# Four masked copies of the queries, as two products on the vector engine instead of four on GpSimd

**Profile.** One profiled execution on the slowest core, in us unless ns is written; L12 is line 12 of the kernel. 1 busy time (PEld: TensorE's weight loads), 2 busy tenths in 40 slices (PEclk: granted clock), 3 DMA queues, 4 the chain that ended last, 5 costly groups with the idle time before them and its releaser, 6 DMA issues.

```text
span 1501.6 us, 26868 instructions
## 1 busy us (share of the span) xinstructions
PE 1086.7 (72%) x10351; PEld 892.4 (59%) x10351; DVE 877.4 (58%) x2342; ACT 527.1 (35%) x1125; POOL 463.5 (31%) x599
## 2 busy tenths in 40 slices
PE   3726733998978988495676488499899899897561
PEld 2615512866668666395565377377677686785451
DVE  5685778684767675133685111385777675767611
ACT  2233523273523535131220255125245245244020
POOL 2021021052722464203315500484251340531214
PEclk9656555898969989598775599799899998898576
DMA  9000000000000000373000388200000000011053
GB/s 307 32 15 1 21 15 7 2 15 1 2 3 17 14 1 2 112 264 119 29 8 29 130 269 262 74 19 26 1 2 9 1 2 8 1 44 71 16 151 86
DMA packets 66285, 82.14 MB, mean 55 GB/s; under 512 B 17704, under 2 KB 53232, under 8 KB 65904
## 3 DMA queue, kind: packets, MB, share of 16 engines
q1 hardware_dynamic: 62064, 72.02, 15.3%
q0 software_dynamic: 4096, 8.40, 1.8%
HBM read 65.06 MB, written 15.34 MB: 54 GB/s over the span
## 4 chain that ended last, share of the span: by engine, by line
PE 51%; DVE 25%; POOL 9%; DMA 7%; issue 5%; ACT 3%; SPq 0%; DVEq 0%; POOLq 0%; ACTq 0%
PE psum L568 42%; PE psum L572 9%; DMA region_a<-e_dram 5%; DVE stats L1553 2%; POOL sorted_dram L2579 1%; POOL sorted_dram L2637 1%; POOL region_a L2641 1%; DVE mx L1974 1%; DVE region_b L1553 1%; DVE soft L1971 1%; POOL soft L2514 1%; DVE mv L1557 1%; DVE region_a L1563 1%; POOL region_a L2514 1%; DVE region_b L1872 1%
## 5 line engine op out<-in xcount | busy, mean ns | idle before, releaser
L568 PE MATMUL psum<-xnT,wd 128*128 128x256 f32 x600 | 156.5, 416 | 1.6 <-DVE t_a L2166 1.6
L568 PEld LDWEIGHTS psum<-xnT,wd 128*128 128x128 f32 x600 | 121.6, 210 | 21.1 <-DVE t_a L2166 2.0
L2446 POOL TENSOR_TENSOR veps<-mv,eps 128x2 f32<-128x2 f32 (+1 forms) x52 | 10.9, 209 | 371.6 <-DVE mv L1557 371.3
L572 PE MATMUL psum<-consts,xn 128*128 128x128 f32 x88 | 26.1, 403 | 132.2 <-DVE xn L1563 124.7
L568 PE MATMUL psum<-region_b,region_a 128*128 128x128 f32 (+1 forms) x696 | 93.3, 293 | 16.4 <-DMA region_a<-e_dram 15.2
L2556 POOL TENSOR_TENSOR region_b<-t_a,t_b 128x256 f32<-128x256 f32 x128 | 92.3, 728 | 39.8 <-DVE t_b L2166 33.2
L1207 ACT ACTIVATE probsT<-psum 128x512 f32<-128x512 f32 (+1 forms) x134 | 71.7, 559 | 93.5 <-PE psum L572 88.1
L572 PE MATMUL psum<-consts,soft 128*128 128x128 f32 (+1 forms) x432 | 70.8, 293 | 45.2 <-DVE soft L1778 19.7
L572 PEld LDWEIGHTS psum<-consts,xn 128*128 128x128 f32 x88 | 14.9, 169 | 142.6 <-issue 132.2
L568 PEld LDWEIGHTS psum<-region_b,region_a 128*128 128x128 f32 (+1 forms) x696 | 83.5, 202 | 26.7 <-DMA region_a<-e_dram 22.6
L1203 ACT ACTIVATE soft<-soft 128x512 f32<-128x512 f32 (+1 forms) x110 | 66.7, 607 | 78.6 <-POOL soft L2514 53.9
(11 more groups left out here) (449 smaller groups left out, 2770.6 us busy)
## 6 DMA issues: line engine op xcount, KB each, us to landing
region_a<-e_dram SPq DMA_DIRECT2D x39, 514.0 KB, 4.7
region_a<-e_dram SPq DMA_DIRECT2D x19, 768.0 KB, 5.9
wd<-wd_dram SPq DMA_DIRECT2D x1, 4582.0 KB, 24.5
region_b<-e_dram SPq DMA_DIRECT2D x1, 4096.0 KB, 12.0
y_sorted_dram<-region_b SPq DMA_DIRECT2D x58, 64.0 KB, 4.5
region_b<-sorted_dram SPq DMA_DIRECT2D x13, 256.0 KB, 3.2
sorted_dram<-hpad SPq DMA_DIRECT2D x1, 3072.0 KB, 13.2
region_c<-sorted_dram SPq DMA_DIRECT2D x12, 256.0 KB, 3.4
```

What stands on the lines that cost most here:

```text
L568: return nc.tensor.matmul(o, l, r, start=start, stop=stop)
L572: return nc.tensor.transpose(o, i, ident[0:n, 0:n])
```

**Starting point.**

- median of 3 runs: 1507.6 us (1504.82 to 1508.98)
- the profiled execution: 1503.38 us
- its span in the profile: 1501.6 us
- busy: PE, DVE, ACT, POOL: 1086.7, 877.4, 527.1, 463.5 us
- mean granted clock of TensorE: 0.812 of full speed
- POOL's masked copies (L2505 and L2507): 32, of 0.92 us each (median)
- first start of L2505, of its last: 371.8 us, 557.2 us

**Reference program.**

```python
h = layernorm(x); h = conv(h)                  # causal, three taps, each channel by itself
q, k, v = split(h @ attn_w, 3)                 # (32, 64, 128) each
q = q * cos + rotate_half(q) * sin
k = k * cos + rotate_half(k) * sin
scores = einsum('bqhd,bkhd->bhqk', q, k) / sqrt(8)
p = softmax(where(causal, scores, -1e30))
y = einsum('bhqk,bkhd->bqhd', p, v) @ proj_w
```

**Patch.** DVE makes the copies right behind the sum of the rotation, stream by stream, and before it moves that stream's values: one product writes the first three copies (128 partitions by 768 columns), one the fourth (256 columns). Both read the 256 columns of rotated queries and a table of masks, repeated through strides of zero. DVE waits for its own sum first. POOL's function and its call go, and a pause takes the place of its step. The counts of the semaphore that TensorE waits on stay as they were.

```diff
@@ program_d1, DVE
                 own.did(V.tensor_tensor(W.t_a[:, 0:2, :], W.t_a[:, 0:2, :], W.t_b[:, 0:2, :], ALU.add), stage("d1", "ready", s))
+                READY = stage("d1", "ready", s)
+                dve.wait_ge(READY.sem, READY.at(g, 0))
+                q, rows = W.t_a[:, 0, :].unsqueeze(1), C["rowgroup_q"]
+                for o, i, n in ((W.grouped3, 0, 3), (W.grouped4[3].unsqueeze(1), 3, 1)):
+                    own.did(V.tensor_tensor(o, bc(q, [P, n, N2]), bc(rows[:, i:i + n].unsqueeze(2), [P, n, N2]), ALU.mult),
+                            stage("d1", "rowgroup", s))
                 values(own, g, t, W, None)
                 yield
@@ program_d, POOL
-                def group_queries():
-                    READY, RG = stage("d1", "ready", s), stage("d1", "rowgroup", s)
-                    pool.wait_ge(READY.sem, READY.at(g, 0))
-                    q, rows = W.t_a[:, 0, :], C["rowgroup_q"]
-                    own.did(G.tensor_scalar(W.grouped4[0], q, rows[:, 0:1], None, ALU.mult), RG)
-                    for i in range(1, 4):
-                        own.did(G.tensor_scalar(W.grouped4[i], q, rows[:, i:i + 1], None, ALU.mult), RG if i == 3 else None)
-
@@
                     norm_of_norm(2)
-                    yield from pause(3)
-                    group_queries()
-                    yield
+                    yield from pause(4)
                     yield from softmax_heads("l1f")
```

**After the run.** The kernel now needs 0.64% more time.

The changed kernel is slower: 1511.83 us in the median of 20 runs, against 1502.3 us in 20 runs of the kernel before. The ratio is 1.0064, with a 95% interval of 1.0051 to 1.0077: 9.6 us, between 7.7 and 11.6. (Three of these 20, with a median of 1507.6 us, were known ahead of the prediction; the other 17 have one of 1501.85, and all 20 reach from 1497.71 to 1509.01.)

What follows compares the result with a forecast made beforehand. The prediction took DVE to bound layer 1's feed-forward attention: 5.5 us of copies against about 1.8 us of slack towards POOL delay each of two rounds by 3.7 us, 7.5 in all, giving 1515.1 us, range 1510.5 to 1520.0.

Steps and rivals of the forecast that it cites:

- slower by over 0.3%: Whole kernel: the outcome given chance 0.81, against 0.13 for within 0.3% and 0.06 for faster by over 0.3%.
- DVE's rotation and score steps form a row without gaps, and the copies lengthen it by their own time: Layer 1's feed-forward attention: copies before DVE's eight score steps move its rotation's end from 555.41 to 560.9 us.
- A stream's two products take 1.39 us: DVE's copies after each rotation sum: 970 ns for 768 columns plus 417 for 256, 5.5 us for four streams.
- way to the other side: DVE's products overlap or are read faster, about 0.9 us a stream: delay 1.8 us per stage, time 1511 us.
- POOL's 14.7 us leave the chain: POOL's sixteen masked copies, 14.7 us, stop delaying its eight subtractions, which still need DVE's maxima.
- the slack between the two rows: DVE's lead on POOL at the last subtraction: about 1.8 us, less than the 5.5 us of copies added.
- TensorE paces the stage behind this point as before: Behind POOL's last subtraction: TensorE's pace is unchanged, so the 3.7 us delay stays, twice, 7.5 us in all.
- a way to more: TensorE's longer waits lower its clock, adding some 3 us; no separate chance given.

**Why the prediction was right, and where it was short.**

The kernel became slower by 9.6 us (7.7 to 11.6) since the copies were moved onto the engine whose own row of work was about to bound the stage: four streams' copies add 5.2 us to DVE's row in each of two rounds, and POOL's row had been only 1.7 us longer than DVE's. The prediction gave 0.81 to slower by over 0.3%, and that came; one of its steps fell short. Point by point:

- *DVE's rotation and score steps form a row without gaps, and the copies lengthen it by their own time.* Right. From the first stream's sum to the last of the first eight exponentials the stage took 23.55 us before and 27.11 after, 3.56 us more (3.7 forecast), and the chain after lies on DVE up to POOL's last subtraction. With the copies made twice on DVE the stage took 32.44 us, and with no copies on any engine 21.80.
- *A stream's two products take 1.39 us.* Each was sized well (958 and 418 ns measured, 970 and 417 forecast), but they overlap at their ends and take 1.30 us in the chain. DVE's way to the first score step grew by 5.2 us, not 5.5. The prediction's way to the other side, 0.9 us a stream, is not what the trace shows. The Trainium skill, page "VectorE: DVE Perf Modes", section "The TRN2 errata — SBUF-src ops pay a fixed extra latency per instruction", gives (N + 151)/0.96 ns for an f32 sum of two tensors; by that formula, an estimate for N = 768 is 957 ns. This trace agrees, with 958 ns for a product of that size.
- *POOL's 14.7 us leave the chain, and bring no more than the slack between the two rows.* Right. POOL waited 28.2 us for DVE's first maximum instead. When the copies were left out altogether, which takes these 14.7 us from POOL without giving DVE anything, the stage became only 1.75 us shorter. That is the slack between the two rows, forecast as 1.8.
- *TensorE paces the stage behind this point as before, so the delay stays, 7.5 us in all.* The delay stayed: the two stages grew by 7.1 us, and from the last of the eight exponentials to DVE's next step in the chain TensorE took 19.2 us before and after. The measured difference is 9.6 us (7.7 to 11.6), so this step was short by about 2 us: it took everything outside the stages as unchanged. In the profiles those parts took 3.2 us longer, among them 1.5 us in 80 equal matmuls, around which TensorE's granted clock was 0.83 in place of 1.00. The prediction had named a lower clock, some 3 us, as a way to more.

Whether these 2 us belong to the change stays open. The same 80 matmuls were as slow in a kernel with no copies on any engine, which was faster than the kernel before by 6.2 us (3.2 to 9.2), so their 1.5 us do not come from the delay. With the copies made twice on DVE the time grew by 18.2 us (12.5 to 24.1) where the stages grew by 17.8. A delay of about the same size put on POOL (a fifth copy per stream, DVE untouched) lengthened the stages by 7.9 us and, as TensorE's granted clock in the stage fell to 0.81, the stretches behind them by 1.0 us each; the time grew by 8.3 us (4.7 to 11.9). No interval here is narrow enough to show or to exclude 2 us. The profiles of these three kernels and of the kernels before and after differ by 5.5 us in the parts that no kernel changed, in no order of delay; the two kernels with copies on DVE are the longest there, and twice the copies are no longer than once.

The absolute time, 1511.83 us, lies 3.3 us below the forecast 1515.1, though the difference came out 2 us larger than forecast, since the median of all 20 runs of the kernel before is 5.3 us below that of the first three, from which the forecast started.

The main cause of the 9.6 us is thus shown for 7.1 of them: four streams' copies on DVE, 5.2 us in each of two rounds, less the 1.7 us by which POOL's row had been the longer one.

**What to carry to other kernels.**

When work is moved off the engine that the chain names, look for the engine that would be named next: add up its own row over the same stretch, with no waits in it, and take the difference as all there is to gain (1.75 us here, not 14.7). The mean busy share hides it: before the change DVE was 58% busy over the span, but 24.2 of 25.1 us from the first product of the rotation to the last of the eight exponentials (stretch; us; busy us and instructions of PE, its loads, DVE, ACT and POOL; granted clock; DMA share; GB/s):

```profile
543.73:568.87 25.14, 22.49 (x204) 15.39 (x202) 24.23 (x41) 11.25 (x24) 22.75 (x25) 1.00 0.00 1
```

The Trainium skill's page "Perfetto Trace Analysis", section "Optimizing Scalar/DVE Operations", says that a saturated DVE may be relieved by moving work to GpSimd, though the shared read port may undo it. This case agrees with the first half: with the copies taken back from POOL, as two faster operations on a DVE that was full, the time grew by 9.6 us.

**What the runs showed of the hardware that was not expected.**

A DVE sum with two SBUF operands (L2039, 128 × 512) took 691 to 693 ns in the kernel after, where POOL has nothing to do at that time. While POOL made its copies, some took longer. The line in the kernel with the fifth copy, and then in the kernel after:

```profile
L2039 DVE TENSOR_TENSOR t_a<-t_a,t_b x4: 691/802/939, 368.9 to 552.5; 128x512 f32<-128x512 f32 x4
```

```profile
L2039 DVE TENSOR_TENSOR t_a<-t_a,t_b x4: 691/692/693, 370.3 to 555.1; 128x512 f32<-128x512 f32 x4
```

In the kernel before the longest was 823 ns, and POOL's copies, 916 ns at the shortest, took up to 1054. So where a sum and a copy overlapped in these traces, one of the two took 0.1 to 0.25 us longer. The Trainium skill's page "SBUF — State Buffer", section "Who interferes with whom", states that a DVE instruction with two SBUF inputs contends with a GpSimd instruction that reads SBUF. The trace agrees in that. By the same page of the Trainium skill, section "Summary: rules for kernel authors", the second one waits until the first has finished; here a sum that began in the middle of POOL's copies ran 0.13 to 0.25 us longer, far less than a copy's 0.92, and the measurement decides. It hardly bears on the result: it made DVE's row about 0.1 us longer in a round before, and not after.
